# Attention and mixture-of-experts layer: maxima with filler matmuls, a spread load queue, fewer GpSimd sums at the end, and wide loads in the last stage

## The chip, the core and the metric

The kernel runs on one core of one Trainium2 chip. The metric is the device time of one execution in microseconds; of the kernel before, three runs gave 2230.29, 2233.96 and 2237.64 us, so the median is 2233.96 us.

## The reference

One transformer layer in float32 on x of 2 x 2048 x 512 (4096 tokens):

```
xn  = layernorm(x)
Q   = xn @ Wq + bq      (16 heads of 32)
K,V = xn @ Wk + bk, xn @ Wv + bv   (2 key/value heads; 8 query heads share one)
attn = softmax(causal(Q K^T / sqrt(32)))
a   = (attn V) @ Wo + bo
ffn = sum over the 2 chosen of 8 experts: w_e * (silu(xn G_e) * (xn U_e)) D_e
      + (silu(xn SG) * (xn SU)) SD         (experts 352 wide, the shared part 704)
out = x + a + ffn
```

## The kernel before

The program has four stages that follow each other: projections, routing and the shared part (to about 541 us of the profiled execution), attention (to about 1633 us), the experts in 71 slots of 128 tokens (to about 2120 us), and a last stage, called the combine here, that multiplies the attention result by Wo and adds it to what the other stages left in `y_scratch`. A product that has to be exact to float32 is made of three matmuls on a high and a low part of each operand (names that end in `_h` and `_l`).

**Attention.** The work is cut into 8 units (batch and group of 4 heads), each unit into 4 blocks of 512 queries, each block into steps of 128 keys: 320 steps in 32 blocks. In the last unit the blocks run from the longest to the shortest, so that blocks 28, 29, 30 and 31 have 16, 12, 8 and 4 steps. In a step TensorE makes scores (`scores`, tile `p_sc`, three banks in turn), ScalarE takes the exponential into `probs` (the first step of a block into `prob_sum`), and TensorE multiplies by V (`weigh`, tile `p_o`). The exponentials of a block are summed in two ways: GpSimd adds the first steps of a block into `prob_sum` (`add`, line 1184; `by_gpsimd` at line 949 says which), and TensorE sums the rest with a column of ones after the block's last step (`sums`, lines 1414 and 1423, tile `p_prep`).

The softmax needs each query's maximum before its block begins. TensorE makes the same scores once more, transposed, in pieces of two matmuls (`piece`, line 1349, into two banks of `p_prep` in turn); VectorE reduces each piece (lines 1263, 1266 and 1273); after a block's last piece VectorE makes a small table `max_T` (`fin`, lines 1287 to 1301), and the SyncE queue copies it in 8 small DMAs into two extra rows of the queries (`set_max`, line 1131). The first score matmul of a block waits for those 8 DMAs (line 1369). A piece waits until VectorE has read the piece two before it (line 1343).

The 16 pieces of `ATOMS[:FIRST]` (8 of block 0, of the kind "diagonals", and the first 8 of block 1, of the kind "edge") run ahead of the first score. All others lie between the score matmuls of the steps, as a plan of costs (`spread_over_steps`, `layout`) says; it gives to each step g a list `BESIDE[g]`, and the last piece of block 1 and its `fin` lie in step 1.

**The SyncE queue in attention** (`attention_sync`) issues in program order: the loads of queries (`load_q`, three DMAs of 256 KB for a block, line 1111) of blocks 1 and 2, the maxima of block 0, the loads of blocks 3 to 7 and of the second pair of keys (`load_k(1)`, three DMAs, line 1119), and then step by step the maxima, further loads and the stores of results.

**The combine** works on 32 tiles of 128 tokens with a ring of four. SyncE loads the attention result of a tile (`load_at`, 256 KB, each row 512 bytes long, line 1741) and its row of `y_scratch` (line 1759); ScalarE makes `at_h`, VectorE `at_l`, TensorE does 12 matmuls (line 1769), VectorE adds (line 1790), and ScalarE issues the store (line 1795). SyncE waits for every expert's result to be in `y_scratch` (line 1752) ahead of the first row of `y_in`; from tile 4 on it issues the load of tile t when tile t-4 has been split (`sp.wait_ge(at_lo, t - IN_RING + 1)`), and right behind it a load of `y_in` that waits until tile t-4 has been added.

## Time and profile before

| | us |
|---|---|
| median of three runs | 2233.96 (2230.29 to 2237.64) |
| the profiled execution, its own time | 2229.41 |
| its span, from first to last instruction | 2227.7 |
| TensorE busy in the span | 2136.5 (96%) |
| VectorE, ScalarE, GpSimd busy | 1471.3, 1207.2, 1234.1 |
| mean granted clock of TensorE | 0.975 of 2.4 GHz |

TensorE is busy nearly all the time, so the profile is read for the places where it is not, or where it runs at the lower of its two clocks. A granted clock of 1.00 is 2.4 GHz and 0.50 is 1.2 GHz. Times of rows count from the span's start; in a chain of waits each piece of work starts when what released it has ended.

### The profile page before, as it was taken

What the parts mean: (1) busy time and instruction counts of PE and PEld (TensorE: products, weight loads), DVE (VectorE), ACT (ScalarE), POOL (GpSimd) and SP (SyncE); (2) the same over time, 40 slices, a digit from 0 to 9 for tenths busy, and PEclk for the clock granted to TensorE, in tenths of its full rate; (3) what the DMA queues carried; (4) which work ended last, traced back from release to release, by engine and by line L of the source; (5) the groups of instructions that cost most, each with busy time, mean ns of one, the idle gap of its engine ahead of it and who ended that gap; (6) DMA issues with size and microseconds to landing.
All of it is one profiled execution on the core that took longest, in us unless ns stands there. A gap on an engine that the chain in (4) does not pass through costs nothing.

```text
span 2227.7 us, 35594 instructions
## 1 busy us (share of the span) xinstructions
PE 2136.5 (96%) x11748; PEld 1470.5 (66%) x11748; DVE 1471.3 (66%) x2788; ACT 1207.2 (54%) x2149; POOL 1234.1 (55%) x522
## 2 busy tenths in 40 slices
PE   7999999998899999999999999999989999999988
PEld 5778777776445454545545455554469999999876
DVE  4333333336676677777767776776369999999934
ACT  4222222221255465556646555666579999999821
POOL 3122111112277798998979899799854444444300
PEclk9999999998699999999999999999999999999999
DMA  7332232342400202011030111001057644444477
GB/s 228 119 104 90 99 100 97 102 128 57 100 20 21 58 21 53 20 39 39 21 72 21 40 23 37 11 6 49 8 174 196 138 76 82 78 75 80 81 206 242
DMA packets 117670, 178.79 MB, mean 80 GB/s; under 512 B 22928, under 2 KB 47504, under 8 KB 117168
## 3 DMA queue, kind: packets, MB, share of 16 engines
q1 hardware_dynamic: 94496, 130.61, 20.4%
q0 software_dynamic: 18448, 38.24, 9.5%
q10 hardware_dynamic: 4608, 8.39, 1.0%
q8 instruction: 72, 1.18, 0.2%
q14 instruction: 46, 0.38, 0.1%
HBM read 104.95 MB, written 71.70 MB: 79 GB/s over the span
## 4 chain that ended last, share of the span: by engine, by line
PE 56%; DVE 6%; POOL 6%; DMA 4%; issue 1%; SPq 1%; ACT 1%; ACTq 0%; DVEq 0%; POOLq 0%
PE p_sc L1373 11%; PE p_o L1397 10%; PE p_prep L1349 10%; PE p_yr L1700 6%; PE p_gr L1689 6%; PE p_ur L1689 6%; POOL prob_sum L1184 6%; PE p_prep L1423 2%; DMA at<-attention_scratch 2%; DVE chunk_max L1263 2%; PE p_prep L1414 1%; DVE masked_scores L1266 1%; DVE masked_scores L1273 1%; DMA y_scratch<-ye,slot_token_and_weight 1%; PE p_hTr L1679 1%
## 5 line engine op out<-in xcount | busy, mean ns | idle before, releaser
L1184 POOL TENSOR_TENSOR prob_sum<-prob_sum,probs 128x2048 f32<-128x2048 f32 (+1 forms) x175 | 795.4, 4545 | 171.6 <-ACT probs L1230 130.9
L1230 ACT ACTIVATE probs<-p_sc 128x512 f32<-128x512 f32 x960 | 521.9, 601 | 363.6 <-PE p_sc L1373 247.5
L1263 DVE TENSOR_REDUCE chunk_max<-p_prep 128x1 f32<-128x1024 f32 x256 | 303.0, 1215 | 86.2 <-PE p_prep L1349 85.8
L1266 DVE CUSTOM_DVE_ANT_0 masked_scores<-p_prep,masked_tail 128x640 f32<-128x640 f32 (+3 forms) x256 | 252.4, 1019 | 90.4 <-PE p_prep L1349 90.2
L1397 PE MATMUL p_o<-probs,v_all 128*32 128x512 f32 (+3 forms) x2304 | 268.2, 538 | 0.1
L1549 POOL DMA_INDIRECT y_scratch<-ye,slot_token_and_weight x71 | 133.3, 1877 | 239.5 <-ACT ye L1624 239.5
L1634 DVE TENSOR_TENSOR gu_lr<-weights,gu_hr 128x704 fp32r<-128x704 f32 x284 | 240.3, 887 | 7.0 <-ACT gu_hr L1579 5.0
L1373 PE MATMUL p_sc<-q_rest,k_early 98*128 98x512 f32 x524 | 211.9, 437 | 5.5 <-DMA q_rest<-max_T 5.5
L373 POOL TENSOR_TENSOR hT_l<-hf,hT_h 128x512 fp32r<-128x512 f32 x40 | 51.9, 1298 | 296.7 <-ACT hT_h L434 296.7
L1579 ACT ACTIVATE gu_hr<-weights 128x704 fp32r x284 | 208.8, 788 | 9.6 <-DMA weights<-in_L_ffn_w_up 3.9
L1349 PE MATMUL p_prep<-k_early,q_rest 96*128 96x512 f32 (+2 forms) x608 | 191.4, 402 | 18.9 <-DVE chunk_max L1263 11.7
L1373 PE MATMUL p_sc<-q_rest,k_other 98*128 98x512 f32 x524 | 205.0, 433 | 2.7 <-DMA q_rest<-max_T 1.7
L1349 PE MATMUL p_prep<-k_other,q_rest 96*128 96x512 f32 (+2 forms) x608 | 179.9, 379 | 11.0 <-DVE chunk_max L1263 6.8
L1373 PEld LDWEIGHTS p_sc<-q_rest,k_early 98*128 98x128 f32 x524 | 93.8, 193 | 118.3 <-ACT probs L1230 89.1
L1373 PEld LDWEIGHTS p_sc<-q_rest,k_other 98*128 98x128 f32 x524 | 91.3, 190 | 120.0 <-ACT probs L1230 92.6
L1349 PEld LDWEIGHTS p_prep<-k_early,q_rest 96*128 96x128 f32 x608 | 116.8, 204 | 69.7 <-DVE chunk_max L1263 26.9
L1349 PEld LDWEIGHTS p_prep<-k_other,q_rest 96*128 96x128 f32 x608 | 112.6, 192 | 51.3 <-DVE chunk_max L1263 14.9
L1273 DVE CUSTOM_DVE_ANT_0 masked_scores<-p_prep,masked_tail 128x128 f32<-128x128 f32 (+3 forms) x256 | 114.3, 487 | 48.1 <-PE p_prep L1349 46.6
L734 PE MATMUL p_out<-xT_h,gu_h 128*128 128x512 f32 x352 | 140.5, 399 | 0.0
L734 PE MATMUL p_out<-xT_l,gu_h 128*128 128x512 f32 x352 | 139.5, 396 | 0.0
L734 PE MATMUL p_out<-xT_h,gu_l 128*128 128x512 f32 x352 | 139.5, 396 | 0.0
L1230 ACT ACTIVATE prob_sum<-p_sc 128x512 f32<-128x512 f32 x128 | 74.7, 600 | 113.3 <-PE p_sc L1373 82.1
(218 smaller groups left out, 4220.5 us busy)
## 6 DMA issues: line engine op xcount, KB each, us to landing
q_rest<-q_columns_scratch SPq DMA_DIRECT2D x84, 256.0 KB, 4.6
q_columns_scratch<-qT_h SPq DMA_DIRECT2D x32, 256.0 KB, 2.0
q_columns_scratch<-qT_l SPq DMA_DIRECT2D x32, 256.0 KB, 2.1
xr<-in_L_attn_x SPq DMA_DIRECT2D x32, 256.0 KB, 2.9
xn_scratch<-xn SPq DMA_DIRECT2D x8, 1024.0 KB, 5.5
y_scratch<-y_sb SPq DMA_DIRECT2D x32, 256.0 KB, 2.0
attention_scratch<-o_sb SPq DMA_DIRECT2D x32, 256.0 KB, 5.0
at<-attention_scratch SPq DMA_DIRECT2D x32, 256.0 KB, 4.2
```

The costliest lines, as they stand in the source:

```text
L734: ins = pe.matmul(dst, w_(c), x_[:, c, :], start=(c == 0 and j == 0), stop=(c == DK - 1 and j == 2))
L1184: pool.tensor_tensor(total, total, probs_of(g)[:, t0:HG], ALU.add).then_inc(added, 1)
L1230: act.activation(probs_of(g)[:, qt], p_sc[:, n % SC_BANKS], ACT.Exp, scale=SCALE).then_inc(exp_done, 1)
L1263: dve.tensor_reduce(chunk_max[:, b % 2, at:at + 1], bank, AX.X, ALU.max).then_inc(x_read, 1)
L1266: dve.tensor_tensor_reduce(out=masked_scores[:, n % 2, 0:cols], in0=bank[:, 0:cols], in1=mask[:, 2 * QB - cols:2 * QB], scale=1.0, scalar= ...
L1273: ins = dve.tensor_tensor_reduce(out=masked_scores[:, n % 2, QB * j:QB * j + cols], in0=bank[:, QB * j:QB * j + cols], in1=mask[:, 2 * QB ...
L1349: return pe.matmul(bank[:, at:at + cols], q_[0:KROWS, h_, t * P:(t + 1) * P], k_[0:KROWS, k0:k0 + cols], start=True, stop=True)
L1373: ins = pe.matmul(bank, keys(u)[:, kt * P:(kt + 1) * P], queries(block_of(g))[:, :, qt * P:(qt + 1) * P], start=True, stop=not masked)
L1397: ins = pe.matmul(columns(p_o, h_, t0), v_, moved(probs_of(g), h_, t0), start=(kt == 0), stop=end_of_block(g))
L1579: act.activation(gu_h[:, c], w_gu[:, bass.ds(e, 1), c].rearrange("p a b n -> p (a b) n"), ACT.Copy).then_inc(gu_hi, 1)
L1634: dve.tensor_tensor(gu_l[:, c], w_gu[:, bass.ds(e, 1), c].rearrange("p a b n -> p (a b) n"), gu_h[:, c], ALU.subtract).then_inc(gu_lo, 1)
L1689: ins = pe.matmul(dst[:, 0:H], xh[:, c, :], wh[:, c, n, :], start=(c == 0 and j == 0), stop=(c == DK - 1 and j == 2))
```

## The change

Four edits. First, `by_gpsimd` takes one step less from GpSimd in all four blocks of the last unit, where it was the first of them alone; TensorE's `sums` takes these three steps (303, 312 and 317). Second, the query loads of blocks 3 to 7 and `load_k(1)` are no longer issued in a row ahead of the steps: one goes out ahead of each of the steps 0 to 5. Third, behind each piece of `ATOMS[:FIRST]` TensorE runs two ("diagonals") or three ("edge") matmuls of 96 x 128 by 96 x 512 into bank 2 of `p_sc`, whose result nothing reads. The change's short description speaks of 24 pieces; in this program `FIRST` covers 16, so there are 8 x 2 + 8 x 3 = 40 such matmuls. Fourth, the combine loads the attention result in groups of four tiles into two buffers (1 MB in rows of 2048 bytes), the first four tiles one by one as before; the second group's load is issued ahead of the wait for `y_scratch`, and group n + 1 when the last tile of group n - 1 has been split.

```diff
-                return 0 < kt <= ADDED_UP_TO[qb] - (block_of(g) == LAST_UNIT)
+                return 0 < kt <= ADDED_UP_TO[qb] - (block_of(g) >= LAST_UNIT)
...
                 set_max(0)
-                for b in range(3, 2 * NQB):
-                    load_q(b)
-                load_k(1)
                 for g in range(NG):
+                    if g < 2 * NQB - 3:
+                        load_q(3 + g)
+                    elif g == 2 * NQB - 3:
+                        load_k(1)
...
                 for a in ATOMS[:FIRST]:
                     piece(a)
+                    if a[0] != "fin":
+                        for r in range(2 if a[0] == "diagonals" else 3):
+                            pe.matmul(p_sc[:, 2, :], k_early[0:KROWS, 0:P], k_early[0:KROWS, 0:QB],
+                                      start=True, stop=True)
...
+            def rows_of(t):
+                return (at_near, at_far)[t // 4 % 2][:, :, t % 4 * P:(t % 4 + 1) * P]
...
+            def load_tile(sp, t):
+                sp.dma_start(rows_of(t), at_d[0:GROUPS, :, t * P:(t + 1) * P].rearrange("g p q -> p g q")
+                             ).then_inc(at_first[t], 16)
+
+            def load_four(sp, n):
+                sp.dma_start((at_near, at_far)[n % 2][:], at_d[n // NQB * GROUPS:(n // NQB + 1) * GROUPS, :,
+                                                               n % NQB * QB:(n % NQB + 1) * QB].rearrange(
+                    "g p q -> p g q")).then_inc(at_loaded[n % 2], 16)
...
-                for t in range(IN_RING):
-                    load_at(sp, t)
+                for t in range(4):
+                    load_tile(sp, t)
                 sp.wait_ge(dn_lo, HC * SLOT_TILES)
+                load_four(sp, 1)
                 sp.wait_ge(y_stored, 16 * SLOT_TILES)
                 for t in range(TILES):
                     k = t % IN_RING
-                    if t >= IN_RING:
-                        sp.wait_ge(at_lo, t - IN_RING + 1)
-                        load_at(sp, t)
+                    if t % 4 == 0 and 4 <= t < TILES - 4:
+                        sp.wait_ge(at_lo, t)
+                        load_four(sp, t // 4 + 1)
                     wait(sp, out_done, t - IN_RING + 1)
                     sp.dma_start(y_in[:, k], y_t[t]).then_inc(y_loaded[k], 16)
```

TensorE at the start of attention, before: the matmuls of the first pieces stand back to back.

```order
2172 L1349 MATMUL p_prep<-k_early,q_early 128x128
2173 L1349 MATMUL p_prep<-k_early,q_early 128x256
2174 L1349 MATMUL p_prep<-k_early,q_early 128x384
2175 L1349 MATMUL p_prep<-k_early,q_early 128x512
2176 L1349 MATMUL p_prep<-k_early,q_early 128x128
```

The same place now (line 1350 was 1349; line 1436 is the new one):

```order
2172 L1350 MATMUL p_prep<-k_early,q_early 128x128
2173 L1350 MATMUL p_prep<-k_early,q_early 128x256
2174 L1436 MATMUL p_sc<-k_early 128x512 x2
2175 L1350 MATMUL p_prep<-k_early,q_early 128x384
2176 L1350 MATMUL p_prep<-k_early,q_early 128x512
2177 L1436 MATMUL p_sc<-k_early 128x512 x2
2178 L1350 MATMUL p_prep<-k_early,q_early 128x128
2179 L1350 MATMUL p_prep<-k_early,q_early 128x256
```

Two matmuls into `p_sc` have come behind each piece of two; behind the eight pieces of block 1 it is three. The SyncE queue at the start of attention, before (row 185 carries the maxima of block 0, row 188 those of block 1):

```order
184 L1111 DMA q_rest<-q_columns_scratch 32x4x512 x6
185 L1131 DMA q_early<-max_T 1x16x32 x8
186 L1111 DMA q_rest<-q_columns_scratch 32x4x512 x15
187 L1119 DMA k_other<-k_columns_scratch 32x2048 x3
188 L1131 DMA q_rest<-max_T 1x16x32 x8
```

The SyncE queue there now:

```order
184 L1111 DMA q_rest<-q_columns_scratch 32x4x512 x6
185 L1131 DMA q_early<-max_T 1x16x32 x8
186 L1111 DMA q_rest<-q_columns_scratch 32x4x512 x6
187 L1131 DMA q_rest<-max_T 1x16x32 x8
188 L1111 DMA q_rest<-q_columns_scratch 32x4x512 x9
189 L1119 DMA k_other<-k_columns_scratch 32x2048 x3
```

Of 18 loads of 256 KB that stood between the two sets of maxima, 6 are left there, and 12 have moved behind the second set. GpSimd at the end of attention, before (row 238 holds the last adds of block 29, rows 240 and 242 those of block 30, row 244 that of block 31):

```order
238 L1184 TENSOR_TENSOR prob_sum<-prob_sum,probs 128x2048 x5
239 L1207 DMA slot_token_and_weight<-slot_scratch 128x142
240 L1184 TENSOR_TENSOR prob_sum<-prob_sum,probs 128x2048 x2
241 L1191 TENSOR_TENSOR o_sb<-o_raw,inv_sum 128x512
242 L1184 TENSOR_TENSOR prob_sum<-prob_sum,probs 128x2048 x2
243 L1520 DMA xg<-xn_scratch,slot_token_and_weight 128x512 x2
244 L1184 TENSOR_TENSOR prob_sum<-prob_sum,probs 128x1536
```

GpSimd there now:

```order
238 L1185 TENSOR_TENSOR prob_sum<-prob_sum,probs 128x2048 x4
239 L1208 DMA slot_token_and_weight<-slot_scratch 128x142
240 L1185 TENSOR_TENSOR prob_sum<-prob_sum,probs 128x2048 x2
241 L1192 TENSOR_TENSOR o_sb<-o_raw,inv_sum 128x512
242 L1185 TENSOR_TENSOR prob_sum<-prob_sum,probs 128x2048
243 L1525 DMA xg<-xn_scratch,slot_token_and_weight 128x512 x2
```

One add is gone from each of the blocks 29, 30 and 31. The plan of costs follows by moving two entries of `BESIDE` one step forward: a piece of block 31 from step 309 to 308, and its `fin` from step 314 to 313.

## Rows read from the trace of the kernel before

**Rows 1.** Stretches, start of attention, TensorE: length, busy (matmuls), granted clock, DMA share, GB/s.

```profile
544.70:563.40 18.70, 14.11 (x33) 0.50 0.47 99
563.40:577.00 13.60, 13.36 (x37) 0.50 1.06 215
577.00:584.60 7.60, 5.88 (x32) 1.00 1.01 206
...
587.90:600.80 12.90, 12.82 (x43) 0.50 0.11 22
```

**Rows 2.** Chain of waits: start us, us, what.

```profile
563.42 0.43 PE p_sc L1373
...
578.33 0.18 DVE max_pair L1287
...
579.16 0.22 DVE max_T L1301
...
583.74 4.12 DMA q_rest<-max_T
...
1609.90 0.23 PE p_sc L1373
...
1617.20 1.71 DMA q_rest<-max_T
```

**Rows 3.** Costliest groups of the page, VectorE: count, busy us, mean ns, idle before.

```profile
L1266 DVE CUSTOM_DVE_ANT_0 masked_scores<-p_prep,masked_tail 128x640 f32<-128x640 f32 (+3 forms) x256 | 252.4, 1019 | 90.4 <-PE p_prep L1349 90.2
...
L1273 DVE CUSTOM_DVE_ANT_0 masked_scores<-p_prep,masked_tail 128x128 f32<-128x128 f32 (+3 forms) x256 | 114.3, 487 | 48.1 <-PE p_prep L1349 46.6
```

**Rows 4.** Timeline, start of attention, TensorE and VectorE: start, us, work, [idle before].

```profile
544.71 1.51 PE L1349 MATMUL p_prep<-k_early,q_early 96*128 96x128 f32 x4 [3.90 <-PEq L99]
...
563.22 0.63 PE L1373 MATMUL p_sc<-q_early,k_early 98*128 98x512 f32 x1
...
566.33 0.82 DVE L1266 CUSTOM_DVE_ANT_0 masked_scores<-p_prep,masked_tail 128x640 f32<-128x640 f32 x1 [1.63 <-PE p_prep L1349]
```

**Rows 5.** Timeline, start of attention, the SyncE queue.

```profile
561.00 7.22 SPq L1111 DMA_DIRECT2D q_rest<-q_columns_scratch  x15
...
579.40 4.93 SPq L1131 DMA_DIRECT2D q_rest<-max_T  x8
```

**Rows 6.** Timeline, end of attention, TensorE and GpSimd.

```profile
1594.35 2.34 PE L1423 MATMUL p_prep<-probs,ones_v 128*32 128x512 f32 x32
1600.25 1.31 PE L1414 MATMUL p_prep<-prob_sum,ones_v 128*32 128x512 f32 x8 [3.57 <-POOL prob_sum L1184]
...
1576.75 23.45 POOL L1184 TENSOR_TENSOR prob_sum<-prob_sum,probs 128x2048 f32<-128x2048 f32 x5
```

**Rows 7.** Stretches at the lower clock later in the program, TensorE.

```profile
628.20:634.90 6.70, 6.37 (x21) 0.50 0.43 99
...
1600.80:1607.50 6.70, 6.70 (x26) 0.51 0.04 11
...
2133.60:2140.30 6.70, 5.74 (x14) 0.50 0.77 233
```

**Rows 8.** Timeline, combine, TensorE and the SyncE queue.

```profile
2134.56 0.79 PE L1769 MATMUL p_a<-wo_h,at_h 128*128 128x512 f32 x1 [3.19 <-DVE at_l L1776]
...
2126.48 1.76 SPq L1759 DMA_DIRECT2D y_in<-y_scratch  x4
2128.28 0.43 SPq L1741 DMA_DIRECT2D at<-attention_scratch  x1
```

**Rows 9.** Stretches of the combine: length, busy of PE, PEld, DVE, ACT, POOL, clock, DMA share, GB/s.

```profile
2120.30:2131.40 11.10, 11.07 (x49) 8.83 (x47) 2.58 (x4) 2.25 (x4) 1.55 (x1) 1.00 0.50 121
...
2140.40:2224.40 84.00, 76.69 (x324) 59.37 (x322) 34.63 (x54) 15.79 (x25) 0.00 (x0) 1.00 0.79 244
```

**Rows 10.** Combine: waits from 2105 us; DMA queues 2140 to 2222 us (packets, MB, share).

```profile
ACT at_h L1738 <- DMA at<-attention_scratch: 71.9, 25, 10.1
...
q1 hardware_dynamic: 16585, 13.00, 57.2%
q10 hardware_dynamic: 3694, 6.74, 21.5%
```

More of the change, by code:

```diff
@@ L1711, in layer_kernel @@
             acc = sb("acc", [P, IN_RING, D])
+            at_far = sb("at_far", [P, GROUPS, QB])
             sb("pad_to_rows", [P, (W_GU + HC * D) * E + 2 * W_GU + H + 2 * HC * D + 2 * D + 2 * HC * P + HC * P
-                               + GROUPS * D - 2 * GROUPS * D - 2 * GROUPS * IN_RING * P - 2 * IN_RING * D])
-            at = sb("at", [P, IN_RING, GROUPS, P])
+                               + GROUPS * D - 2 * GROUPS * D - 2 * GROUPS * IN_RING * P - 2 * IN_RING * D
+                               - GROUPS * QB])
+            at_near = sb("at_near", [P, GROUPS, QB])
             banks = [pb(f"p_a{n}", [P, D]) for n in range(8)]
@@ L1718, in layer_kernel @@
             wo_loaded, wo_hi, wo_lo = sem("wo_loaded"), sem("wo_hi"), sem("wo_lo")
-            at_loaded = [sem(f"at_loaded{k}") for k in range(IN_RING)]
+            at_first = [sem(f"at_first{t}") for t in range(4)]
+            at_loaded = [sem("at_loaded0"), sem("at_loaded1")]
             y_loaded = [sem(f"y_loaded{k}") for k in range(IN_RING)]
@@ L1731, in wo_lower @@
                 dve.tensor_tensor(wo_l[:, g, :], wo[:, g, :], wo_h[:, g, :], ALU.subtract).then_inc(wo_lo, 1)
+            def rows_of(t):
+                return (at_near, at_far)[t // 4 % 2][:, :, t % 4 * P:(t % 4 + 1) * P]
             def upper(act, t):
-                act.wait_ge(at_loaded[t % IN_RING], 16 * (t // IN_RING + 1))
+                if t < 4:
+                    act.wait_ge(at_first[t], 16)
+                else:
+                    act.wait_ge(at_loaded[t // 4 % 2], 16 * ((t // 4 + 1) // 2))
                 wait(act, a_done, t - IN_RING + 1)
@@ L1737, in upper @@
                     act.wait_ge(dn_lo, HC * SLOT_TILES)
-                act.activation(at_h[:, t % IN_RING], at[:, t % IN_RING], ACT.Copy).then_inc(at_hi, 1)
-            def load_at(sp, t):
-                sp.dma_start(at[:, t % IN_RING], at_d[t // KT * GROUPS:(t // KT + 1) * GROUPS, :,
-                                                      t % KT * P:(t % KT + 1) * P].rearrange("g p q -> p g q")
-                             ).then_inc(at_loaded[t % IN_RING], 16)
+                act.activation(at_h[:, t % IN_RING], rows_of(t), ACT.Copy).then_inc(at_hi, 1)
+            def load_tile(sp, t):
[5 more added lines that the diff above has]
+                    "g p q -> p g q")).then_inc(at_loaded[n % 2], 16)
             def combine_sync(sp):
@@ L1775, in lower @@
                     dve.wait_ge(at_hi, t + 1)
-                    dve.tensor_tensor(at_l[:, t % IN_RING], at[:, t % IN_RING], at_h[:, t % IN_RING], ALU.subtract
+                    dve.tensor_tensor(at_l[:, t % IN_RING], rows_of(t), at_h[:, t % IN_RING], ALU.subtract
                                       ).then_inc(at_lo, 1)
```

## The prediction

> **What bounds the kernel now.** I read the page first: TensorE is busy for 96% of the span, at a mean clock of 0.975, so time can only come from stretches where it waits or runs at the lower clock. Then the stretches, the chain of waits and the timelines of three places.
>
> *Start of attention.* TensorE stands still for 3.90 us ahead of 544.71 [rows 4], and its granted clock is then 0.50 through 32 us, up to 577 [rows 1]. The reader should see two causes at once: until 563.4 the engine is only 14.1 of 18.7 us busy, because pieces and VectorE's reductions take turns, and from 563.4 to 577 it is busy 13.36 of 13.6 us and still at 0.50. VectorE, which should set the pace, waits for it: 1.63 us ahead of the first piece behind the scores [rows 4]. The maxima of block 1 are ready at 579.4 [rows 2]; the last of their DMAs is issued at 583.7 and lands 4.12 us later, where the same step takes 1.71 us at 1617 [rows 2], because 18 loads of 256 KB went out from 561 on [rows 5] and the DMA engines are full until 584 (shares 1.06 and 1.01) [rows 1]. TensorE, back at 1.00 since 577, waits for it until 587.9 and works 12.9 us more at the lower clock [rows 1].
>
> *End of attention.* TensorE reaches the sums of block 29 at 1594.4, has done its four steps at 1596.7 and waits 3.57 us for GpSimd's last adds, five of them in a row of 23.45 us, or 4.69 each [rows 6]. Behind the wait it runs 6.7 us at the lower clock [rows 7].
>
> *Combine.* The first four tiles take 11.10 us without a gap [rows 9]. Then TensorE waits 3.19 us: tile 4's load was issued only at 2128.28, behind the four `y_in` loads that wait for `y_scratch` [rows 8]; another 6.7 us at 0.50 follow [rows 7]. From 2140.4 on TensorE is busy 76.69 of 84.00 us [rows 9], and ScalarE's wait for these loads, 71.9 us in 25 times [rows 10], says what its gaps are: each tile's load is requested when the tile four before it has been split and comes too late.
>
> **The change part by part.** The sum is made against the profiled execution, 2229.41 us; the median of the three runs is 4.55 above it.
>
> *Fillers.* A matmul of 512 columns costs 0.43 us at 0.50 and 0.23 at 1.00 [rows 2]. Two "diagonals" pieces hold 1280 columns, 2.5 such matmuls, and get four fillers: 6.5 matmuls, 2.8 us at the lower clock and 1.5 at the full one, beside VectorE's four reductions of 0.487 us, 1.95 [rows 3]. An "edge" piece holds 832 columns on the mean and gets three: 4.6 matmuls, 2.0 us or 1.06, beside 1.02 us of VectorE [rows 3]. So at the full clock the fillers are hidden by the reductions, or nearly; at the lower one they set the pace, and TensorE has no gap from 544.7 on. All turns on when the clock rises. The low stretches in which TensorE works all or nearly all the time last 6.7 us at nine places, three of which are in [rows 7], and 12.9 and 13.6 us at two places [rows 1]. I take the former, the usual length; counted from the fall of the clock near 543, that is a rise near 549.7. Then 5.0 us at 2.8 a pair make 1.8 pairs, the other 2.2 pairs go at 1.95 and eight edge pieces at 1.06: the first score comes at 549.7 + 4.3 + 8.5 = 562.5 instead of 563.2 [rows 4], **-0.7**. Should the clock rise only at 558 (12.9 us), it is 544.7 + 11.2 + one edge piece of 2.0 + 7 x 1.06 = 565.3, +2.1; if it never rises, 544.7 + 11.2 + 16.0 = 571.9, +8.7.
>
> The gain lies behind. From 563.2 to 579.4 (16.2 us) VectorE has eight edge pieces, 8.2 us, and the table, 1.05 us (578.33 to 579.38 [rows 2]). With TensorE at the full clock I add 1.9 us until the first of these pieces is there (five score matmuls of 0.23 and an exponential of 0.6 between them) and 0.5 for waits: 11.6, **-4.6**. The bounds are 0 (the clock falls back once the fillers are past) and -7.0 (VectorE alone).
>
> *Loads.* Of the 18 loads 6 remain ahead of the maxima of block 1. The 18 hold the DMA engines for some 22 us (562 to 584), so 6 take some 7.5 and are through before 574. The last of the 8 small DMAs should land in 1.71 instead of 4.12 us: **-2.4**, with 0 as the other end. The 12 loads behind them are for blocks 5 to 7 and the next pair of keys, which nothing needs before TensorE's plan comes to unit 1, so they cost nothing; they do run into no other maxima, as those of block 2 come 40 us later. What is late next is the 8 issues themselves (4.93 us in a row [rows 5]): TensorE still waits about 1.5 us for them, and may lose the clock again. Now that costs 12.9 us at 0.50 [rows 1]; with 6.7 us instead half the difference, 3.1, is saved, and if it isn't lost at all some 5. I take **-1.5**, the ends being 0 and -5.
>
> *Fewer adds on GpSimd.* Block 29 loses one add of 4.69, so GpSimd ends near 1595.5. TensorE's four sums of 1280 columns in all cost 2.15 us, so a full step of 512 is 0.86, and the piece that now comes one step earlier 0.3: it is through at 1594.35 + 0.3 + 2.15 + 0.86 = 1597.7 and waits for nothing: -2.6. No wait, so I take the clock to hold, which halves 6.7 us of work: -3.3, less 0.3 where ScalarE's exponentials set the pace. Blocks 30 and 31 give TensorE a full step (0.86) and one of 384 columns (0.65), both on the path that leads into the experts: +1.5. GpSimd's adds there were off that path, so their absence gains nothing. Together **-4.1**; ends -1 (the clock falls all the same) and -5.6.
>
> *Wide loads.* Tiles 4 to 7 are loaded before `y_scratch` is waited for, and every later group is asked for about two groups ahead, so the 3.19 us wait, the low stretch and the gaps go. What bounds then is TensorE: 12 x 0.23 = 2.76 us a tile, 88.3 us for 32, so from 2120.3 to 2208.6 instead of 2224.4, -15.8. Against that: the megabyte load of group 1 runs beside the last two scatters into `y_scratch`, on which tiles 1 to 4 wait by way of ScalarE's copy and the first `y_in`; I set 1.0 to 1.5 us for that and 1 for small waits: **-13.5**. The added wait for a whole group split stands on SyncE ahead of one `y_in` only, and that one already waits for an addition that VectorE makes later in its own order, so nothing new is held. The transfers should fit: the stores move 6.74 MB in 21.5% of 82 us, 383 GB/s; if the other two streams, now 13.00 MB in 57.2% [rows 10], reached that in rows of 2 KB, a tile's 0.79 MB would take 2.05 of 2.76 us. Ends: -6 (transfers bound, below) and -15.8.
>
> Sum: -0.7 - 4.6 - 2.4 - 1.5 - 4.1 - 13.5 = -26.8, so 2202.6 against the profile and 2207 at the level of the median.
>
> The Trainium skill ("TensorE: Matmul & The Clock Gate", Part 1) says that one kernel ran 6, 11 or 14 matmuls at the lower clock in different runs and warns against fitting a count. [...] By 6 to 14 matmuls from 544.7 on, an estimate, the rise would come between 547 and 551, the first score within 1.5 us of mine, and the sum between -28 and -26.
>
> **The rivals.**
> *A, the fillers keep TensorE slow.* The stretch from 563.4 shows that full work alone need not bring the clock back for 13.6 us [rows 1]. With a rise at 558 and no gain behind it the start gives +2.1 - 2.4 = -0.3: the sum is -17.9, the median 2216. Against it: nine of the stretches end after some 6.7 us.
> *B, the fall comes back.* The fillers end with the 16th piece. From then to 574 TensorE would have some 8 us of work in 11, and the wait ahead of 587.9 was enough to lose the clock [rows 1]. Then -4.6 shrinks to -1.5: sum -23.7, median 2210.
> *C, transfers bound the combine.* If the 244 GB/s of [rows 9], against the stores' 383, is all that three streams get together, the 84 us remain and only the wait and the low stretch go, -6: sum -19.3, median 2215. For it: DMA share 0.79 over the whole stretch. Against it: the share falls in the gaps between the bursts, which the single loads cause.
> *D, slower: `y_in` behind the megabyte.* The first `y_in` of a group queues behind 1 MB on the same queue. A group of four takes 13.0 us now (104.1 / 8); the rest of the change gives -13.3, so to end 6.7 us slower a group must take 15.5 us, which is 3.15 MB at 203 GB/s. The stage reached 244 [rows 9] with rows of 512 bytes; at 200 GB/s a group takes 15.7 and the median is 2242.
>
> **How the numbers follow.** The forecast (2207) has 0.53, B 0.20, A 0.15, C 0.10, D 0.02. A measurement of this kernel can tell about 0.3%, 6.7 us, from no change. A, B and C are all faster by more than that, and only A and C together, at their worst ends, come within it: faster 0.95, same 0.03, slower 0.02. Downward the range takes in the better ends of the next low stretch (-3.5) and of the combine (-2.3) and some 6 us for the level of a median, as the three runs differ by 7: 2195. Upward it takes in A, B and C with 3 us to spare: 2219.
>
> **What would show it.** Granted clock 1.00 from about 550 to 563, the last issue of block 1's maxima followed by under 2 us to landing, and the first score of block 1 near 579 instead of 587.9; no wait ahead of the sums of block 29 and no low stretch behind it; in the combine no wait of ScalarE for loads, and 2.76 us a tile. The forecast is wrong if the clock stays at 0.50 up to 563, or if TensorE's gaps in the combine return under the name of `y_in` or of the megabyte loads.

## The result and the profile after

The changed kernel takes **2205.84 us** (median; 2204.60 to 2207.43) against 2234.53 for the kernel before on the same chip: the ratio is 0.9873 with a 95% interval of 0.9855 to 0.9891. The forecast was 2207. The total is right, but partly by luck: the first step of the sum, the fillers, is wrong by its whole amount, and other terms were larger than forecast. The profiled execution took 2207.43 us with a span of 2205.7, which is 22.0 less than the span before. The projections took 2.0 us longer in this execution, so places at the start of attention are compared by their distance from the first piece (544.71 before, 546.71 after). In the experiments below, one execution of spread_alone (3288.18 us) and one of the kernel before beside it (2778.32 us) ran at a mean granted clock of 0.57 and 0.69; the ratios leave them out, the medians do not.

*Start of attention.* Stretches of TensorE and the others in the changed kernel: length, busy time of PE, PEld, DVE, ACT, POOL, then granted clock, DMA share, GB/s (they answer to [rows 1]).

```profile
546.70:564.70 18.00, 17.99 (x50) 14.71 (x51) 10.97 (x44) 1.10 (x1) 2.86 (x3) 0.53 0.43 89
564.70:569.50 4.80, 4.80 (x23) 3.97 (x22) 4.36 (x9) 0.00 (x0) 0.00 (x0) 1.00 0.61 124
569.50:581.50 12.00, 10.42 (x49) 5.38 (x47) 9.53 (x24) 5.05 (x9) 3.67 (x2) 1.00 0.39 82
581.50:585.20 3.70, 2.62 (x16) 1.27 (x8) 3.70 (x4) 0.60 (x1) 0.90 (x1) 1.00 0.03 3
585.20:598.80 13.60, 13.38 (x46) 6.81 (x49) 9.07 (x21) 4.78 (x8) 0.00 (x0) 0.50 0.87 180
```

The fillers do close TensorE's gaps: 17.99 of 18.00 us. But the clock, which in this execution falls only at 547.6, 0.9 us after the first piece, comes back only at 564.7, not near 549.7, and at the lower clock the fillers delay the pieces. So the first score comes later, as the timeline of TensorE shows:

```profile
546.71 0.47 PE L1350 MATMUL p_prep<-k_early,q_early 96*128 96x128 f32 x2 [3.91 <-PEq L99]
...
569.52 0.40 PE L1374 MATMUL p_sc<-q_early,k_early 98*128 98x512 f32 x1
```

That is 22.8 us after the first piece, where it was 18.5 [rows 4]. In return the next part is quicker, as the chain of waits shows (start, us, what; it answers to [rows 2]):

```profile
581.21 0.22 DVE max_T L1302
...
585.79 1.74 DMA q_rest<-max_T
```

The table of block 1 is done at 581.43, 11.9 us after the first score instead of 16.2. Together that is 34.7 us from the first piece, and it was 34.7 before. What has changed is the landing, 1.74 us instead of 4.12: the queue of SyncE now has six loads ahead of the maxima and the others behind them (it answers to [rows 5]):

```profile
565.43 2.95 SPq L1111 DMA_DIRECT2D q_rest<-q_columns_scratch  x6
581.45 4.93 SPq L1131 DMA_DIRECT2D q_rest<-max_T  x8
586.42 4.41 SPq L1111 DMA_DIRECT2D q_rest<-q_columns_scratch  x9
```

*End of attention,* timeline of TensorE (it answers to [rows 6]):

```profile
1587.67 3.19 PE L1424 MATMUL p_prep<-probs,ones_v 128*32 128x512 f32 x40
1590.68 1.04 PE L1415 MATMUL p_prep<-prob_sum,ones_v 128*32 128x512 f32 x8
...
1607.68 0.50 PE L1374 MATMUL p_sc<-q_rest,k_other 98*128 98x512 f32 x1 [2.46 <-DMA q_rest<-max_T]
...
1613.49 3.57 PE L1424 MATMUL p_prep<-probs,ones_v 128*32 128x512 f32 x32
...
1628.38 0.40 PE L1694 MATMUL p_gr<-gu_hr,xT_hr 128*128 128x352 f32 x1 [3.52 <-DVE gu_lr L1639]
```

The wait of 3.57 us ahead of the sums of block 29 is gone. Further on, the wait for the maxima of block 31 is 2.46 us where it was 1.68, and the clock is at 0.50 from 1609.2 to 1616.0, where it was not before. From the sums of block 29 to the first expert matmul it is 40.7 us; it was 41.4 (1594.35 to 1635.77).

*Combine.* TensorE's timeline, then the stretch from there, then ScalarE's waits for loads (they answer to [rows 8 to 10]):

```profile
2117.79 0.50 PE L1789 MATMUL p_a<-wo_h,at_h 128*128 128x512 f32 x1 [0.70 <-DVE at_l L1796]
```

```profile
2117.80:2202.40 84.60, 84.60 (x372) 69.73 (x372) 41.10 (x61) 17.86 (x29) 0.51 (x1) 1.00 0.84 274
```

```profile
ACT at_h L1753 <- DMA at_near<-attention_scratch: 2.3, 1, 2.3
```

After one wait of 0.70 us TensorE works 84.60 of 84.60 us: 31 tiles at 2.73. ScalarE's wait for loads went from 71.9 us in 25 times to 2.3 in one. The stage takes 88.9 us from its first weight load to the end of its last matmul; it took 104.3.

Placed end to end, the two profiles differ by +2.0 us up to the first piece, -3.9 from there to the end of block 1, -4.8 from there to the end of block 28, -0.7 to the first expert matmul, +0.9 in the experts and -15.5 from the combine's first weight load on: -22.0, as the unrounded parts add up. The medians differ by 28.7; the profiled execution before lay 5.1 us below its median, the one after 1.6 above.

### The profile page after: what moved, and what is told of

It is laid out like the page before. It is cut to its first block, busy times and chain, and to the rows that moved or that the text cites. A ratio compares the mean times of both kernels' runs of the same rounds, so it can differ in the third digit from the quotient of the medians.

```text
span 2205.7 us, 35693 instructions
## 1 busy us (share of the span) xinstructions
PE 2131.2 (97%) x11812; PEld 1473.1 (67%) x11812; DVE 1473.5 (67%) x2788; ACT 1205.8 (55%) x2149; POOL 1216.4 (55%) x519
## 3 DMA queue, kind: packets, MB, share of 16 engines
q1 hardware_dynamic: 83408, 130.61, 20.5%
## 4 chain that ended last, share of the span: by engine, by line
PE 63%; DVE 6%; DMA 2%; SPq 1%; issue 1%; ACT 1%; ACTq 0%; POOL 0%; DVEq 0%
PE p_sc L1374 12%; PE p_o L1398 11%; PE p_prep L1350 11%; PE p_yr L1705 6%; PE p_ur L1694 5%; PE p_gr L1694 5%; PE p_a L1789 4%; PE p_prep L1424 3%; DVE chunk_max L1264 3%; DMA y_scratch<-ye,slot_token_and_weight 2%; PE p_prep L1415 1%; SPq L1131 1%; DVE masked_scores L1267 1%; PE p_sc L1377 1%; DVE masked_scores L1274 1%
## 5 line engine op out<-in xcount | busy, mean ns | idle before, releaser
L1185 POOL TENSOR_TENSOR prob_sum<-prob_sum,probs 128x2048 f32<-128x2048 f32 (+1 forms) x172 | 782.5, 4549 | 164.3 <-ACT probs L1231 122.7
L1267 DVE CUSTOM_DVE_ANT_0 masked_scores<-p_prep,masked_tail 128x640 f32<-128x640 f32 (+3 forms) x256 | 252.5, 1019 | 89.2 <-PE p_prep L1350 88.9
L1350 PE MATMUL p_prep<-k_early,q_rest 96*128 96x512 f32 (+2 forms) x608 | 186.9, 393 | 18.3 <-DVE chunk_max L1264 12.4
L1231 ACT ACTIVATE prob_sum<-p_sc 128x512 f32<-128x512 f32 x128 | 74.8, 601 | 114.3 <-PE p_sc L1374 78.8
```

The lines of the kernel that those rows point to most:

```text
L1185: pool.tensor_tensor(total, total, probs_of(g)[:, t0:HG], ALU.add).then_inc(added, 1)
L1231: act.activation(probs_of(g)[:, qt], p_sc[:, n % SC_BANKS], ACT.Exp, scale=SCALE).then_inc(exp_done, 1)
L1267: dve.tensor_tensor_reduce(out=masked_scores[:, n % 2, 0:cols], in0=bank[:, 0:cols], in1=mask[:, 2 * QB - cols:2 * QB], scale=1.0, scalar= ...
L1350: return pe.matmul(bank[:, at:at + cols], q_[0:KROWS, h_, t * P:(t + 1) * P], k_[0:KROWS, k0:k0 + cols], start=True, stop=True)
```

## The experiments

Theory 1 after this comparison: the fillers give back exactly what they cost, and the gain comes from the loads, the adds and the combine. The rivals are the prediction's own account and, later, what each row of the table made doubtful. The table has all runs. A ratio is that to the kernel before on the same chip, whose median was 2230.45 to 2234.53 us there. "Score", "table", "score 1" and "end 1" are the first score, the end of the table of block 1, the first score of block 1 and the start of ScalarE's copy of block 1's result, in us after the first piece. "To experts" goes from the sums of block 29 to the first expert matmul. All five are differences of two rows of a timeline.

| kernel | median us | ratio (95%) | score | table | score 1 | end 1 | to experts |
|---|---|---|---|---|---|---|---|
| before | 2234.53 | | 18.5 | 34.7 | 43.2 | 86.1 | 41.4 |
| changed | 2205.84 | 0.9873 (0.9855-0.9891) | 22.8 | 34.7 | 40.9 | 82.2 | 40.7 |
| changed_again | 2207.82 | 0.9890 (0.9872-0.9908) | 22.4 | 34.2 | 40.4 | 83.5 | 41.2 |
| no_fillers | 2204.35 | 0.9885 (0.9867-0.9903) | 18.5 | 34.7 | 40.8 | 79.2 | 38.1 |
| fillers_alone | 2240.16 | 1.0033 (1.0020-1.0045) | 22.6 | 34.5 | 46.2 | 87.6 | 46.0 |
| spread_alone | 2230.53 | 0.9986 (0.9974-0.9997) | 18.5 | 33.7 | 39.8 | 83.9 | 43.7 |
| adds_back | 2215.10 | 0.9922 (0.9906-0.9939) | 23.8 | 35.6 | 41.8 | 83.2 | 44.1 |
| wide_alone | 2217.06 | 0.9936 (0.9920-0.9951) | 18.5 | 34.7 | 43.3 | 86.5 | 43.5 |
| kept_warm | 2205.67 | 0.9882 (0.9864-0.9900) | 17.3 | 29.2 | 35.4 | 78.8 | 39.9 |
| kept_warm_no_fillers | 2210.02 | 0.9904 (0.9887-0.9920) | 18.5 | 34.6 | 41.4 | 82.9 | 38.1 |
| one_filler | 2206.99 | 0.9881 (0.9859-0.9902) | 19.6 | 35.7 | 41.9 | 80.2 | 38.0 |
| held_longer | 2200.48 | 0.9851 (0.9830-0.9871) | 17.3 | 30.1 | 36.3 | 73.9 | 37.6 |
| halved_fillers | 2213.19 | 0.9913 (0.9898-0.9929) | 23.6 | 35.5 | 43.4 | 86.2 | 38.5 |
| code_moved | 2208.40 | 0.9902 (0.9886-0.9917) | 18.5 | 32.1 | 38.2 | 81.1 | 39.6 |

### The parts alone and undone

**no_fillers**: the changed kernel without the filler loop.

```diff
-                    if a[0] != "fin":
-                        for r in range(2 if a[0] == "diagonals" else 3):
-                            pe.matmul(p_sc[:, 2, :], k_early[0:KROWS, 0:P], k_early[0:KROWS, 0:QB],
-                                      start=True, stop=True)
```

> The changed kernel (2205.8 us) without the 40 filler matmuls; the other three edits stay. Theory 1, the fillers pay back exactly what they cost: with them the first score came 22.8 us after the first piece and the table of block 1 11.9 us after that, 34.8 in all; in the kernel before it was 18.5 and 16.2, 34.7 in all. Then this kernel takes 2204 to 2208 us, TensorE's clock stays low for some 34 us from the first piece, and the first score comes about 18.5 us after the first piece. Theory 2, the prediction's account (the fillers and the stretch behind them are worth 5.3 us): 2211 us. Theory 3, the fillers are pure cost because block 1 is bound by something else: about 2201.5 us.

Theory 1 holds by the place: the table of block 1 is ready at 34.7 us with fillers and without. The time, 2204.35 us, fits it too, but the interval of its ratio (2204 to 2212 us) rules out theory 3 alone. Stretches of this kernel:

```profile
546.50:577.20 30.70, 25.84 (x64) 16.00 (x65) 22.16 (x67) 4.47 (x8) 3.98 (x2) 0.50 0.48 101
577.20:621.60 44.40, 36.71 (x204) 18.71 (x202) 37.29 (x72) 17.93 (x31) 23.64 (x9) 1.00 0.48 99
```

The clock is low for 30.7 us, about as long as before (32), but then it holds through the wait for the maxima, and block 1 ends at 79.2 us: 3 us ahead of the changed kernel, in which the clock falls again at 585.2. These 3 us are not shown to be the fillers' doing: spread_alone has no fillers and the same instructions up to here, its clock falls again at 585.8, and its block 1 ends at 83.9.

**fillers_alone**: the kernel before with these four lines, as + lines, and nothing else.

> The kernel before (2234.5 us) with the 40 filler matmuls and nothing else changed. Theory 1 (they cost 4.3 us and give 4.3 back): 2232 to 2236 us, with the maxima of block 1 still landing some 4 us after their last issue, because all 18 loads are on the queue ahead of them. Theory 2 (the prediction's account): 5.3 us less, 2229. Theory 3 (pure cost): about 2239.

It is 0.33% slower, past the measurement's uncertainty (4.5 to 10.1 us). Theory 3 has the time, 2240.16 us against about 2239, but not the reason: the fillers give their cost back at the table (34.5 us), and the loss comes behind it. SyncE's queue and the chain of waits say why the start is worse here:

```profile
565.07 7.36 SPq L1111 DMA_DIRECT2D q_rest<-q_columns_scratch  x15
```

```profile
584.81 7.33 DMA q_rest<-max_T
```

The fillers delay the table of block 0, so the 15 loads behind its maxima go out 19.1 us after the first piece instead of 16.3 [rows 5], and the maxima of block 1 meet more of their transfers: 7.33 us to landing instead of 4.12 [rows 2]. Where the loads are spread the landing takes 1.74 us with 40 fillers too, so the edits depend on each other. At the end of block 1 the loss is 1.5 us (87.6 against 86.1); 4.6 more lie between the sums of block 29 and the experts (46.0 against 41.4), where the last part of this section looks.

**spread_alone** is the kernel before with the lines below; **wide_alone** is the kernel before with the whole part of the change's diff that belongs to the combine (`rows_of`, `load_tile`, `load_four`).

```diff
-                for b in range(3, 2 * NQB):
-                    load_q(b)
-                load_k(1)
                 for g in range(NG):
+                    if g < 2 * NQB - 3:
+                        load_q(3 + g)
+                    elif g == 2 * NQB - 3:
+                        load_k(1)
```

> The kernel before (2233.8 us) with the spread loads alone. From the first piece to the end of block 1 the kernel without fillers took 79.2 us and the one with wide loads alone 86.5, and these differ there in the spread loads only. Theory 1: this difference of 7 us is the spread loads' (2.4 from the landing of block 1's maxima, the rest from a low stretch of the clock behind the wait that no longer comes): 2227 us. Theory 2 (the prediction's 3.9): 2230. Theory 3 (the transfers collide with later maxima): 2233 or more.

> The kernel before (2234.5 us) with the wide loads of the last stage and nothing else changed. If the last stage's gain (104.3 us down to 88.9 in the two profiles, 15.5) belongs to the wide loads alone: 2219 us, and 88 to 90 us from the first matmul into p_a to the last. By the prediction's term (13.5): 2221. If part of the gain came from the stage before it (a changed phase of the clock, or the scatters): 2224 or more.

The spread loads alone bring 3.1 us (0.14%, 0.7 to 5.8), nearest to the prediction's 3.9; the landing takes 1.74 us here too. The wide loads alone bring 14.3 us (10.9 to 17.9, by the ratio), too wide an interval to tell 13.5 from 15.5. TensorE is busy for 88.83 of 90.10 us:

```profile
2122.20:2212.30 90.10, 88.83 (x386) 72.73 (x384) 41.71 (x63) 19.85 (x32) 1.55 (x1) 0.99 0.80 263
```

This edit has two halves, longer rows and earlier requests, and no run separates them. The DMA queue of SyncE took 57.2% of 82 us for 13.00 MB before [rows 10] and 61.1% of 78 us (2122 to 2200) for 14.68 MB in the changed kernel, 3.6 and 3.2 us of all 16 engines per MB. So a megabyte on this queue became a tenth cheaper; that the earlier requests brought most of the gain is likely, but not shown.

**adds_back**: the changed kernel with GpSimd's adds as before.

```diff
-                return 0 < kt <= ADDED_UP_TO[qb] - (block_of(g) >= LAST_UNIT)
+                return 0 < kt <= ADDED_UP_TO[qb] - (block_of(g) == LAST_UNIT)
```

> The changed kernel (2205.8 us) with one edit undone: GpSimd adds the same steps of the last unit as in the kernel before. Theory 1 (in the profile the edit brought 0.7 us net between block 28 and the first expert matmul, since the wait and the low clock that it removes at block 29 come back at the maxima of block 31): 2205 to 2208 us, with a wait of some 3.5 us ahead of the sums of block 29 and none of over 1 us ahead of block 31. Theory 2 (the prediction's term of 4.1): 2210 us.

Theory 1 falls: undoing this edit costs 7 to 9 us (2215.10 against the 2207.82 and 2205.84 of the changed kernel, on other chips; 7 to 11 us by the ratios), more than theory 2's 4.1 as well. TensorE's timeline:

```profile
1587.91 2.34 PE L1424 MATMUL p_prep<-probs,ones_v 128*32 128x512 f32 x32
1593.78 1.93 PE L1415 MATMUL p_prep<-prob_sum,ones_v 128*32 128x512 f32 x8 [3.53 <-POOL prob_sum L1185]
...
1631.99 0.40 PE L1694 MATMUL p_gr<-gu_hr,xT_hr 128*128 128x352 f32 x1 [3.52 <-DVE gu_lr L1639]
```

44.1 us against 40.7 and 41.2 is 3.1 on the mean, at the place itself. Another 3.2 lie in the experts of this profile (488.4 us against 485.2), where the clock is low for 12.5 us instead of 6.0, half of whose difference is 3.2. The last column of the table also says why the comparison of two profiles showed only 0.7: without fillers the new adds give 38.1 (no_fillers) and the old ones 41.4, 43.5 and 43.7, 42.9 on the mean. So the edit is worth 4.8 us there. The 40 fillers cost time at the same place with either set of adds: 2.6 and 3.1 us with the new ones (40.7 and 41.2 in the changed kernel), 1.2 and 3.1 with the old ones (44.1 in adds_back, 46.0 in fillers_alone). What the fillers do there, over 1000 us after they ran, is the question of the last two runs.

### When a filler pays

**kept_warm** and **kept_warm_no_fillers** run 14 matmuls more behind the projections, in the 3.9 us in which TensorE waits for the last store to land:

```diff
+                wait(pe, y_done, TILES - 1)
+                for r in range(14):
+                    pe.matmul(p_dn[:, 0], hT_h[:, 0, 0:P], dn_h[:, 0, :], start=True, stop=True)
```

> The changed kernel (2205.8 us) with 14 more matmuls of 512 columns into the idle bank of p_dn behind the last one of the projections, in the 3.9 us in which TensorE waits for the last store; their result is not read. Theory 1, the clock is lost in that gap, and the fillers can hold a clock that is up: no low stretch ahead of the first score, the first score some 17 us after the first piece instead of 22.8, the table of block 1 some 28 us after it instead of the 34.5 to 34.7 that all kernels with a low clock there showed, and 2199 us. Theory 2, the clock falls at the change of stage whatever TensorE does: low for some 17 us from the first piece as now, table at 34.7, 2206 us.

> The same 14 matmuls in the gap, but without the 40 fillers. Theory 1 (VectorE sets the pace once the clock is up, so that the fillers' own time is not needed): the clock is up at the first piece; TensorE has about 7 us of work in the 16 us of the pieces and may lose the clock within them. If it holds: table of block 1 at about 28 us and 2197 to 2200 us, no worse than with the fillers. If it falls: table between 29 and 34 us and 2200 to 2205 us, and the fillers have a use after all. Theory 2 (the gap is not what costs the clock): as the kernel without fillers, 2204 us.

TensorE's timeline and stretches in kept_warm:

```profile
542.05 3.43 PE L827 MATMUL p_dn<-dn_h,hT_h 128*128 128x512 f32 x14
546.08 0.47 PE L1353 MATMUL p_prep<-k_early,q_early 96*128 96x128 f32 x2 [0.60 <-PEq L99]
```

```profile
546.10:579.20 33.10, 29.49 (x132) 18.86 (x136) 28.31 (x78) 6.72 (x11) 7.40 (x5) 1.00 0.46 97
579.20:592.80 13.60, 13.32 (x50) 6.81 (x53) 8.95 (x21) 4.78 (x8) 0.00 (x0) 0.50 0.89 183
```

The clock is up from the first piece on, the first score comes at 17.3 us and the table of block 1 at 29.2 instead of 34.2 to 34.7. So, with the fillers in place, it was the gap that cost the clock, and fillers hold a clock that is up at no cost seen here: the first score is 1.2 us earlier than without any. The clock then falls at 579.2 for 13.6 us, as it does at 585.7 in changed_again, so the lead is still 4.7 us at the end of block 1 (78.8 against 83.5). The profiled executions differ by 4.5 us, the medians by 2.2 only (2205.67 against 2207.82 on the same chip): the place is theory 1's, the time theory 2's 2206 and not 2199. Without the fillers the 14 matmuls bring nothing: the clock falls 2 us after the first piece and stays low for 51 us instead of 30.7. The median of 2210.02 us lies above every time that was expected.

```profile
546.70:597.80 51.10, 46.52 (x133) 26.52 (x137) 36.75 (x94) 10.44 (x18) 5.54 (x3) 0.50 0.53 110
```

**one_filler**: one filler a piece, which at the lower clock nearly fills the time of VectorE's reductions.

```diff
-                        for r in range(2 if a[0] == "diagonals" else 3):
+                        for r in range(1):
```

> The changed kernel with one filler behind each of the 16 pieces in place of two or three. At the lower clock a pair of diagonals pieces with two fillers is 4.5 matmuls of 0.43 us, 1.94 us, beside VectorE's 1.95, and an edge piece with one is 1.1 us beside 1.02: nearly gap-free, and almost no delay. Theory 1 (the clock comes back about 17 us after the first piece when TensorE has no gap, whatever the fillers are): first score about 19 us after the first piece, clock up from about 17, table of block 1 at about 31 us in place of 34.2 to 34.7, 2203 us. Theory 2 (the clock comes back as late as without fillers, 30 us, since small gaps remain): table at 34.7 and 2205 to 2207 us. Theory 3 (table at 34.7 however the work lies): 2206 us, with the clock up from 17.

Theory 2, though the table is 1 us later than it says: the clock stays low for 34 us, and the table is at 35.7. In the first 17 us TensorE was busy 16.64; with two or three fillers it was 17.00 of 17.00 in changed_again.

```profile
546.10:563.10 17.00, 16.64 (x42) 12.13 (x43) 12.67 (x48) 1.09 (x1) 2.86 (x3) 0.50 0.45 94
```

**held_longer**: kept_warm, and in `scores` two fillers ahead of each later score of block 0 and three ahead of the first of block 1, in the bank that the score itself then writes:

```diff
+                    wait(pe, exp_done, n - SC_BANKS + 1)
+                    if 0 < g <= block_start(1):
+                        for r in range(2 if g < block_start(1) else 3 if qt == 0 else 0):
+                            pe.matmul(p_sc[:, n % SC_BANKS], k_early[0:KROWS, 0:P], k_early[0:KROWS, 0:QB],
+                                      start=True, stop=True)
...
-                    wait(pe, exp_done, n - SC_BANKS + 1)
```

> The kernel with the 14 matmuls in the gap and the 40 fillers, and in addition two fillers ahead of each of the six later scores of block 0 and three ahead of the first score of block 1, into the bank that this score writes next, so that TensorE's small gaps on VectorE (0.3 to 0.7 us each) close. Theory 1 (these gaps and the wait for the maxima cost the clock 33 us after the first piece): no fall there, first score of block 1 still some 35 us after the first piece, its 36 us of work without 13.7 us at the lower clock: end of block 1 at about 73 us in place of 78.8, 2200 us. Theory 2 (the fall comes all the same, or comes a little later and costs as much, as the clock's loss moves from one gap to the next): end of block 1 at 78 to 80 us and 2205 to 2208 us.

Theory 1, in time and place: block 1 ends at 73.9 us (73 expected, 78.8 without), and the median is 2200.48 (2200 expected). Its five runs, 2195.31 to 2202.62, all lie below the eight of the changed kernel (2204.60 to 2208.12), which ran on other chips; by the ratios it is 0.2 to 0.4% ahead, and its interval overlaps that of the changed kernel's first measurement and just misses that of the second. Its stretches:

```profile
546.10:596.10 50.00, 44.60 (x230) 28.33 (x230) 41.60 (x104) 13.43 (x23) 10.75 (x6) 1.00 0.59 124
596.10:664.70 68.60, 60.97 (x344) 32.11 (x336) 54.50 (x114) 34.72 (x61) 54.33 (x18) 1.00 0.14 31
664.70:671.50 6.80, 6.80 (x33) 3.28 (x36) 3.97 (x13) 3.47 (x6) 0.10 (x1) 0.50 0.02 2
```

The full clock holds for 118 us with no more fillers than those of the first 36 us.

### What fillers do a thousand microseconds later

**changed_again**: the changed kernel once more, for a second profile.

> The changed kernel once more, on the same chip as the three above, for a second profile: 2204 to 2208 us. If the fall of the clock near 585 and the one at 1609 are the kernel's and not of one execution, they come again, with the table of block 1 at 34.7 us after the first piece; if they are chance, their places move.

The second fall came again (585.7), the wait for block 31 too, 2.93 us instead of 2.46. So these are taken as the kernel's. The wait is 1.65 to 1.68 us in before, no_fillers, one_filler, spread_alone, wide_alone and kept_warm_no_fillers, and 2.22 to 2.93 in the five profiles with 40 fillers and nothing else in the scores (the changed kernel twice, fillers_alone, adds_back, kept_warm). The chain of waits shows the landing of the last of the eight DMAs, first the changed kernel, then no_fillers:

```profile
1605.13 2.51 DMA q_rest<-max_T
```

```profile
1601.60 1.70 DMA q_rest<-max_T
```

The view of the DMA queues of the changed kernel, 1600.78 to 1607 us (queue and kind, packets, MB, share), has one packet there that no_fillers does not have between its issues:

```profile
q8 instruction: 1, 0.02, 1.0%
```

It is a load of instructions, at 1605.2, 4.4 us after the first of the eight issues; in no_fillers such a packet comes at 1608.7, 11.5 us after the first issue. Theory 1: it is TensorE's code, and 40 matmuls more bring it 7 us forward, into the issues of the maxima. **halved_fillers** cuts each filler into two of 256 columns, **code_moved** has no fillers but 40 small matmuls in the gap ahead of the first piece:

```diff
-                        for r in range(2 if a[0] == "diagonals" else 3):
-                            pe.matmul(p_sc[:, 2, :], k_early[0:KROWS, 0:P], k_early[0:KROWS, 0:QB],
+                        for r in range(4 if a[0] == "diagonals" else 6):
+                            pe.matmul(p_sc[:, 2, 0:QB // 2], k_early[0:KROWS, 0:P], k_early[0:KROWS, 0:QB // 2],
```

```diff
+                wait(pe, y_done, TILES - 1)
+                for r in range(40):
+                    pe.matmul(p_dn[:, 0, 0:P], hT_h[:, 0, 0:P], dn_h[:, 0, 0:P], start=True, stop=True)
```

> The changed kernel with each filler cut in two: 4 and 6 matmuls of 256 columns behind a piece in place of 2 and 3 of 512, so the same columns and 40 more matmuls. In the five kernels with all 40 fillers as they are, a 16 KB packet of the instruction queue comes while SyncE issues the eight maxima of block 31 (at 1605.2 in the changed kernel, the last issue then takes 1.39 us where it takes 0.59 otherwise), TensorE waits 2.2 to 2.9 us for them instead of 1.7, and the clock falls behind that wait. Theory 1 (that packet is TensorE's code, and the fillers moved it there: the kernel without fillers has it at 1608.7, some 11 us after the first of the eight issues, the changed kernel 4.4 us after it): with 40 more matmuls it comes some 7 us earlier still, ahead of the issues; the wait is 1.7 us, and from the sums of block 29 to the first expert matmul it takes 38 us instead of 40.7 to 41.2; 2203 to 2205 us. Theory 2 (the longer wait comes from something else that fillers do at the start of attention): wait 2.5 to 2.9 and 41 us as before, 2206 to 2208 us.

> The changed kernel without the 40 fillers, and with 40 matmuls of 128 columns in the 3.9 us gap ahead of the first piece, whose result is not read: as many matmuls as the fillers are, but none among the pieces. Theory 1 (the place of TensorE's code decides): the packet of the instruction queue comes among the eight issues of block 31's maxima as in the changed kernel, TensorE waits 2.2 to 2.9 us for them, and from the sums of block 29 to the first expert matmul it takes 40 to 41 us, though no filler runs. Theory 2 (the fillers' work at the start of attention decides): wait 1.7 us and 38 us as in the kernel without fillers. Time between 2203 and 2210 us, as the start of attention may keep the low clock for 30 to 53 us.

The place is as theory 1 says in both. In halved_fillers the packet is 3.8 us ahead of the issues and the landing at block 31 is short again; from the sums of block 29 to the experts it takes 38.5 us. In code_moved no filler runs, the packet comes 4.8 us after the first issue, and the landing takes 3.00 us (the stretch 39.6, a little less than expected, as the clock fell for 3.4 us behind it and not for 6.8). At the start of attention its 40 small matmuls, with no fillers, went with a low stretch of 23.9 us and the table at 32.1. The landing at block 31:

```profile
1604.02 3.00 DMA q_rest<-max_T
```

The packet does not move evenly with the number of matmuls: with 14 or 16 more (kept_warm_no_fillers, one_filler) it still comes 11.6 and 11.8 us after the first issue, with 54 (kept_warm) 1.0 us after it. In held_longer it comes 2.8 us ahead of the issues, so 2.3 us of that kernel's lead over kept_warm (37.6 against 39.9 in the last column) are more likely a matter of where the code falls than of the clock at the start.

The time of halved_fillers missed, 2213.19 instead of 2203 to 2205. Part of that looks like the same effect at another place: in this kernel such a packet comes 41.1 us after the first piece, while the maxima of block 1 are under way, and the first score of that block waits for them until 43.4. The rest is not explained: a low stretch of 17.1 us from that wait on instead of 13.6 (block 1 ends at 86.2 us), 3.6 us more up to the end of block 28, and a combine of 92.1 us. Its chain of waits, first there, then at block 31:

```profile
584.92 3.46 DMA q_rest<-max_T
...
1611.12 1.71 DMA q_rest<-max_T
```

## Why the prediction was right and wrong

**Fillers: the step that failed.** "I take the former, the usual length; counted from the fall of the clock near 543, that is a rise near 549.7." It was 564.7, 18 us after the first piece, with 47 matmuls at the lower clock. The starting point was not fixed either: in the profiles that leave the gap empty the clock falls between 1.9 us before the first piece and 1.4 us after it, and with 40 fillers it then stays low for 17.1 us in three of them and 20.5 in adds_back. The 6.7 us of [rows 7] were measured in the middle of long work, the 13.6 us of [rows 1] at this place, and I took the former because there were more of them. The rise at 558, which the prediction gave as the other case, would have missed too. So the first score came 4.3 us later instead of 0.7 earlier. The second half, **-4.6** behind the first score, came as forecast (-4.3), but it is the same time given back: in no_fillers and in the changed kernel the table of block 1 is ready 34.7 us after the first piece. That the two agree so closely is partly chance, as the other profiles with a low clock there lie between 32.1 and 35.7. The two terms together were to bring 5.3 us; they bring nothing that can be seen with the loads spread, and alone the fillers cost 7.4 (4.5 to 10.1). Rival A came nearest to this, but its rise at 558 was too early and its 2216 too high, because the adds and the combine brought more and a further gain lay outside the sum.

The Trainium skill ("TensorE: Matmul & The Clock Gate", Part 1) warns that one kernel ran 6, 11 or 14 matmuls at the lower clock in different runs and that no count should be fitted. The warning stands, with 47 matmuls here; an estimate from those counts, a rise between 547 and 551, did not.

**Loads:** the **-2.4** was right: 1.74 us to landing instead of 4.12, and the first score of block 1 comes 2.3 us earlier. **-1.5** for the next low stretch was not: in the changed kernel it is still 13.6 us long. Together 3.9, measured alone 3.1 (0.7 to 5.8).

**Fewer adds: -4.1.** The wait of 3.57 us went as forecast, and so did the low stretch behind it. The size is 4.8 where no filler disturbs it. In the changed kernel the fillers take 2.6 to 3.1 us at the same place, at the maxima of block 31, which the prediction did not look at: the code of the fillers moves a load of instructions into them, TensorE waits 0.8 to 1.3 us longer, and the clock falls behind that wait. That price belongs to the fillers, and the prediction put it at nothing.

**Wide loads: -13.5** came out larger, 15.5 between the two profiles; alone it is 14.3 (10.9 to 17.9). I had set 2 to 2.5 us for the scatters and small waits; TensorE's one wait is 0.70. Rival C is out: the transfers reached 274 GB/s beside a TensorE that was busy for 84.60 of 84.60 us.

**What made up the sum.** Forecast -26.8: fillers and the part behind them -5.3, loads -3.9, adds -4.1, combine -13.5. The first is 0 to +3 in this company, a loss, which lies at block 31; the loads gave 3.1, the adds 4.8, the combine 14.3 to 15.5. That is 19 to 23 us of the 28.7 between the medians. Another 4.8 us between blocks 1 and 28, which no edit touches, went with 11 us less at the lower clock in these two profiles (27.3 against 38.3); half of that is 5.5. In other kernels here that stretch takes 921 to 927 us with either set of loads; so I put it down to where the low stretches happened to fall, which no run here separates. In that sense the total came right by luck: the missing 5.3 us were made up by the adds, the combine and a difference that the sum did not hold. Nor is it settled why the experts take between 484 and 490 us.

## What to carry to other kernels

In this kernel a filler was worth its time only where the clock was up: close the gap in which the clock is lost first, then fill the small gaps that follow until the next dense stretch. A filler that ran at the lower clock delayed the work that it should speed up. A stretch at the lower clock is to be priced from the rows of its own place, not from the commonest length. And an edit that adds instructions can move the later loads of code: compare the waits for small transfers far behind it before you credit or blame the edit itself.

## What the runs showed of the hardware

A load of instructions (0.02 MB) that came while small DMAs were under way delayed the last of them: 2.51 and 3.00 us to landing instead of 1.70 at block 31; at block 1 of halved_fillers, where one came too, it was 3.46 instead of 1.74. In kept_warm the load came 1.0 us after the first issue, and there the eight issues took 5.50 us instead of 4.93. Forty matmuls more, among the pieces or ahead of them, moved it some 7 us forward; 14 or 16 did not move it. The Trainium skill ("Runtime: NRT & Kernel Launch", Instruction fetch mechanics) says that an engine's instructions are refilled in blocks of 16 KiB by a DMA queue of its own and that crossing such a boundary costs little and is mostly hidden. What paid here was SyncE's transfer beside the block, and then TensorE, which waited for that; where page and rows differ, the 0.8 to 1.7 us above decide.

A wait did not always cost the clock, and the same wait did not cost the same each time: TensorE stands still for 3.52 or 3.53 us ahead of the first expert matmul in every kernel; behind it the clock was low for 3.4 us in the changed kernel, 6.8 in the kernel before, and not at all in held_longer.
